# Ten smaller loads per head, three places for normalised probabilities, another place for the scores, and weights loaded in quarters, in a fused layer of attention and feed-forward

## What was changed

- The loads of a head go from five DMAs to ten (q in two, k in four, v in four). V gets its own semaphores: the first scores of a head wait for q and k alone, the first product with V waits for V.
- Normalised probabilities `pn` have three places in place of two, so VectorE waits for the transposing DMA of three rows ago and not of two rows ago.
- In SBUF `sfb` (scores) and `ptb` (turned probabilities) swap places. In the second half `sfb` lay over `cst` and `stg`, which the projections use until their end; `ptb` lies there now. VectorE's wait ahead of its first evacuation for the last casts and for the last V to be turned is gone (for both halves); the first transposing DMA waits for the last casts.
- Weights are loaded in quarters (1024 columns) in place of halves (2048 columns). In `feed_forward`, from the fifth piece of V1 on, each quarter is loaded as soon as the gate or up product that read its place is done; before, the whole piece waited for the last up product of the pair.
- `xb_in` moves by 2 KB.

```diff
--- before.py
+++ after.py
@@ -49,7 +49,8 @@
 NV2, NX = 2, 3
 NC8 = 8
 NB = 8
-NHP = 5
+NHP = 10
+NPN = 3
 
 
 def make_consts():
@@ -79,7 +80,7 @@
 
 def w_landed(W):
 
-    return 32 * (W // NW + 1)
+    return 64 * (W // NW + 1)
 
 
 def is_qk(u):
@@ -133,12 +134,13 @@
         self.vns_out = sem("vns_out")
 
         self.kv_ring = Ring(ctx, nc, f"kv{hf}_", 2)
+        self.v_ring = Ring(ctx, nc, f"v{hf}_", 2)
         self.s_mm = sem("s_mm")
         self.s_ev = sem("s_ev")
         self.bias_ok = sem("bias_ok")
         self.exp_ok = sem("exp_ok")
         self.pn_ok = sem("pn_ok")
-        self.pt_ring = Ring(ctx, nc, f"pt{hf}_", 2)
+        self.pt_ring = Ring(ctx, nc, f"pt{hf}_", NPN)
         self.o_mm = sem("o_mm")
         self.o_ev = sem("o_ev")
         self.ao_ring = Ring(ctx, nc, f"ao{hf}_", 2)
@@ -318,16 +320,17 @@
             kv = [over((64 + 8 * (hf + 1) * b) * KB, f"kv{hf}_{b}", [128, 4 * n]) for b in range(2)]
             o = 64 + 16 * (hf + 1)
             qb = over(o * KB, f"qb{hf}", [128, 2 * 2 * T])
-            pt = over((o + 8) * KB, f"ptb{hf}", [128, 2 * (n // 128) * 256])
+            sf = over((o + 8) * KB, f"sfb{hf}", [128, 2 * n], F32)
             o += 8 + 8 * (hf + 1)
-            pn = over(o * KB, f"pn{hf}", [128, 2 * n])
-            sf = over((136 if hf else o + 4) * KB, f"sfb{hf}", [128, 2 * n], F32)
+            pn = [over((o + b * 2 * (hf + 1)) * KB, f"pn{hf}_{b}", [128, n]) for b in range(2)]
+            pn.append(over((158 if hf else o + 4) * KB, f"pn{hf}_2", [128, n]))
+            pt = over((136 if hf else o + 6) * KB, f"ptb{hf}", [128, 2 * (n // 128) * 256])
             return kv, qb, pt, pn, sf
 
         ATT = [att(hf) for hf in range(NH)]
         ao = over(156 * KB, "ao", [128, 2 * 512])
 
-        xb_in = over(108 * KB, "xb_in", [128, D], F32)
+        xb_in = over(110 * KB, "xb_in", [128, D], F32)
         xnb = over(136 * KB, "xnb", [128, D])
         xst = over(144 * KB, "xst", [128, 2 * KH])
 
@@ -425,18 +428,18 @@
                 else:
                     e.wait_ge(h.f_mm, TCH * (w - W_WO + 1))
 
-            def load_half(hf, w, k, src):
+            def load_quarter(hf, w, k, src):
                 W = hf * W_ALL + w
-                o = w_at(W) + KH * k
-                e.dma_start(wr[:, o:o + KH], src[:, KH * k:KH * (k + 1)]
+                o = w_at(W) + RANK * k
+                e.dma_start(wr[:, o:o + RANK], src[:, RANK * k:RANK * (k + 1)]
                             ).then_inc(w_ring.sem(W), 16)
 
             def load_w(hf, w, src):
                 W = hf * W_ALL + w
                 if W >= NW:
                     wait_w_free(W)
-                for k in range(2):
-                    load_half(hf, w, k, src)
+                for k in range(4):
+                    load_quarter(hf, w, k, src)
 
             def unit_src(w):
                 n, j = UNITS[w // 2]
@@ -451,7 +454,8 @@
                 e.wait_ge(h.sum_ok, 5 * (v + 1))
                 for w, k, p in ((2 * u, 0, 2), (2 * u + 1, 1, 4), (2 * u, 1, 6), (2 * u + 1, 0, 7)):
                     e.wait_ge(h.p_mm, NP * v + p)
-                    load_half(hf, w, k, unit_src(w))
+                    for r in (2 * k, 2 * k + 1):
+                        load_quarter(hf, w, r, unit_src(w))
 
             def load_u2(hf, c):
                 h = HS[hf]
@@ -474,6 +478,7 @@
                             ).then_inc(h.v2_ring.sem(oc), 16)
 
             for hf in range(NH):
+                h = HS[hf]
                 for w in range(4):
                     if hf == 0 and w % 2 == 0:
                         en = 5 if w == 0 else 7
@@ -483,9 +488,18 @@
                 for u in range(2, NU):
                     load_unit(hf, u)
                 for p in range(IC // 2):
-                    load_w(hf, W_V1 + p, v1_d[128 * p:128 * (p + 1), :])
-                    load_u2(hf, 2 * p)
-                    load_u2(hf, 2 * p + 1)
+                    src = v1_d[128 * p:128 * (p + 1), :]
+                    if p < NW:
+                        load_w(hf, W_V1 + p, src)
+                        load_u2(hf, 2 * p)
+                        load_u2(hf, 2 * p + 1)
+                        continue
+                    for k in range(4):
+                        c = 2 * (p - NW) + k // 2
+                        e.wait_ge((h.g_mm, h.u_mm)[k % 2], c + 1)
+                        load_quarter(hf, W_V1 + p, k, src)
+                        if k % 2:
+                            load_u2(hf, 2 * p + k // 2)
                 for oc in range(DC):
                     load_w(hf, W_WO + oc, wo_d[128 * oc:128 * (oc + 1), :])
                     load_v2(hf, oc)
@@ -569,17 +583,20 @@
                 h = HS[hf]
                 if part == 0 and n >= 2:
                     e.wait_ge(h.o_mm, 4 * (n - 1))
-                if part == 3 and n == H - 1:
+                if part == 6 and n == H - 1:
                     e.wait_ge(h.vns_out, 16 * H)
-                if part == 0:
-                    dst, src = qT(hf, n), qsp_d[n, :, :, hf * T:(hf + 1) * T]
-                elif part < 3:
-                    dst, src = kT(hf, n)[:, part - 1, :], ksp_d[n, :, part - 1, 0:span(hf)]
+                if part < 2:
+                    dst, src = qT(hf, n)[:, part, :], qsp_d[n, :, part, hf * T:(hf + 1) * T]
+                elif part < 6:
+                    c, w = part % 2, span(hf) // 2
+                    a = w * ((part - 2) // 2)
+                    dst, src = kT(hf, n)[:, c, a:a + w], ksp_d[n, :, c, a:a + w]
                 else:
-                    t = span(hf) // 256
-                    a = t * (part - 3)
+                    t = span(hf) // 512
+                    a = t * (part - 6)
                     dst, src = vN(hf, n)[:, a:a + t, :], vsp_d[n, :, a:a + t, :]
-                e.dma_start(dst, src).then_inc(h.kv_ring.sem(n), 16)
+                ring = h.kv_ring if part < 6 else h.v_ring
+                e.dma_start(dst, src).then_inc(ring.sem(n), 16)
 
             def turn_p(hf, f):
                 h = HS[hf]
@@ -589,10 +606,11 @@
                 e.wait_ge(h.pn_ok, f + 1)
                 if x >= 2:
                     e.wait_ge(h.o_mm, x - 1)
-                o = (f % 2) * span(hf)
+                if f == 0:
+                    e.wait_ge(h.cast_ok, 2 * NU)
                 e.dma_start_transpose(
                     ptV(hf)[:, x % 2, 0:tiles(hf, i), q:q + 128],
-                    ATT[hf][3][:, o:o + w]).then_inc(h.pt_ring.sem(f), 16)
+                    ATT[hf][3][f % NPN][:, 0:w]).then_inc(h.pt_ring.sem(f), 16)
 
             def store_o(hf, x):
                 h = HS[hf]
@@ -655,8 +673,9 @@
                             store_o(hf, (s - 12) // 4)
                         if 2 <= s < 2 + NHP:
                             load_head(hf, 1, s - 2)
-                        if 8 <= s % 16 < 8 + NHP and 1 <= s // 16 < H - 1:
-                            load_head(hf, s // 16 + 1, s % 16 - 8)
+                        n, part = divmod(s - 8, 16)
+                        if part < NHP and 1 <= n < H - 1:
+                            load_head(hf, n + 1, part)
                 if hf == 0:
                     store_x(NT - 1, 1)
                 store_o(hf, NXV - 1)
@@ -789,7 +808,7 @@
                             wait_bank_read(e, hf, last_use(q))
                         e.wait_ge(consts_in, 16 * 3)
                     if i == 0 and b == 0:
-                        e.wait_ge(h.kv_ring.sem(m), NHP * h.kv_ring.landed(m))
+                        e.wait_ge(h.kv_ring.sem(m), 6 * h.kv_ring.landed(m))
                     if x >= 2:
                         e.wait_ge(h.s_ev, x - 1)
                     e.matmul(pss[:, o:o + w], qT(hf, m)[:, 0, 128 * i:128 * (i + 1)],
@@ -809,6 +828,8 @@
                         e.wait_ge(h.o_ev, x)
                     else:
                         wait_bank_read(e, hf, last_use(5))
+                    if j == 0:
+                        e.wait_ge(h.v_ring.sem(m), 4 * h.v_ring.landed(m))
                     n = tiles(hf, 2 * j + 1)
                     for d in range(2):
                         for t in range(n):
@@ -1078,8 +1099,6 @@
                     e.wait_ge(h.s_mm, x + 1)
                     if x == 0:
                         wait_projected(e, hf)
-                        e.wait_ge(h.cast_ok, 2 * NU)
-                        e.wait_ge(h.stg_ring.sem(NU - 1), stage_read(NU - 1))
                     e.tensor_scalar(sfb[:, so:so + w], pss[:, (x % 2) * 512:(x % 2) * 512 + w],
                                     0.0, None, op0=ALU.add, op1=ALU.max,
                                     accum_out=mx[:, (f % 2) * 4 + b:(f % 2) * 4 + b + 1]
@@ -1099,9 +1118,9 @@
                     e.wait_ge(h.exp_ok, f + 1)
                     e.reciprocal(linv[:, f % 4:f % 4 + 1], lsum[:, f % 4:f % 4 + 1])
                     e.drain()
-                    if f >= 2:
-                        e.wait_ge(h.pt_ring.sem(f - 2), h.pt_ring.landed(f - 2))
```

(4 more changed lines are left out.)

## What the kernel has to compute

```python
N_HEADS, HEAD_DIM, ROTARY_DIM = 16, 256, 64
def layer(x):                                  # x: (B, S=2048, D=4096)
    xn = layernorm(x)                          # eps 1e-5, no affine part
    q, k, v = [(xn @ w.T).reshape(B, S, 16, 256) for w in (wq, wk, wv)]
    q, k = rope(q), rope(k)                    # the first 64 of 256 features
    aw = where(causal, einsum('bqhd,bkhd->bhqk', q, k), -1e9) / sqrt(256)
    attn = einsum('bhqk,bkhd->bqhd', softmax(aw), v).reshape(B, S, D) @ wo.T
    P = xn @ U1                                # 4096 -> 1024
    gate, up = split(P @ V1 + b1)              # 1024 -> 2 * 11008
    ffn = (silu(gate) * up) @ U2 @ V2 + b2     # 11008 -> 1024 -> 4096
    return x + attn + ffn
```

## Where the time went without the edit

| what | value |
|---|---|
| time, median of 3 runs | 6378.07 us (6352.34 to 6545.87) |
| time of the profiled execution | 6343.14 us |
| its span on the slowest core | 6341.6 us (the eight cores: 6292.1 to 6341.6 us) |
| TensorE busy (matmul) | 5961.6 us, 94% |
| VectorE busy | 2983.2 us, 47% |
| ScalarE busy | 1542.7 us, 24% |
| GpSimd busy | 514.9 us, 8% |
| mean granted TensorE clock, slowest core | 0.979 |
| transposing DMAs `ptb<-pn` | 256, 4.3 us median from issue to landing, 27.6 us at most |
| software DMA queue (weights) | 137088 packets, 43.5% of 16 engines |
| hardware DMA queue (the rest) | 539472 packets, 24.2% of 16 engines |

### One profiled run, no edit

One profiled execution on the slowest core, in us unless ns is written; L12 is line 12 of the kernel. 1 busy time (PEld: TensorE's weight loads), 2 busy tenths in 40 slices (PEclk: granted clock), 3 DMA queues, 4 the chain that ended last, 5 costly groups with the idle time before them and its releaser, 6 DMA issues.

```text
span 6341.6 us, 79813 instructions; the slowest of 8 cores (6292.1 to 6341.6 us)
## 1 busy us (share of the span) xinstructions
PE 5961.6 (94%) x28547; PEld 2827.2 (45%) x29120; DVE 2983.2 (47%) x5029; ACT 1542.7 (24%) x1886; POOL 514.9 (8%) x956
## 2 busy tenths in 40 slices
PE   6999999978988899999999999998989989899999
PEld 3444444434444344444444444443444444444444
DVE  6556565535545454100355565653655655552000
ACT  4111111124444343000011111112444434440000
POOL 0000000000000001001000000000000000000000
PEclk8999999999999999999999999999999999999999
DMA  7676766657668677676666666666576666667776
GB/s 172 116 116 115 120 114 116 116 112 124 123 132 157 130 139 152 155 161 137 125 116 116 117 113 120 117 116 117 105 133 130 133 124 122 124 119 158 136 135 116
DMA packets 676943, 808.14 MB, mean 127 GB/s; under 512 B 447440, under 2 KB 480336, under 8 KB 671952
## 3 DMA queue, kind: packets, MB, share of 16 engines
q0 software_dynamic: 137088, 437.32, 43.5%
q1 hardware_dynamic: 539472, 365.69, 24.2%
HBM read 1034.59 MB, written 109.05 MB: 180 GB/s over the span
## 4 chain that ended last, share of the span: by engine, by line
PE 79%; DMA 10%; DVE 3%; SPq 2%; issue 2%; DVEq 1%; ACT 1%; ACTq 0%; POOL 0%; POOLq 0%; another core or an unknown queue 0%
PE pb L773 39%; PE psf L915 14%; DMA ptb<-pn 8%; PE psz L879 6%; PE psu L852 6%; PE psg L852 5%; PE psf L925 3%; PE pso L816 3%; DVE pn L1104 1%; PE pss L795 1%; PE pss L800 1%; SPq L613 1%; DVEq L1101 1%; DMA vns<-stg 1%; DMA kv<-vsp 1%
## 5 line engine op out<-in xcount | busy, mean ns | idle before, releaser
L773 PE MATMUL pb<-xs,ssum_b 128*128 128x512 bf16 x5395 | 1204.7, 379 | 9.6 <-DVE ssum_b L1013 3.7
L915 PE MATMUL psf<-ot,wr 128*128 128x512 bf16 x4019 | 900.9, 379 | 4.1
L879 PE MATMUL psz<-act,u2r 128*128 128x512 bf16 x2676 | 705.2, 385 | 141.0 <-DVE zacc L1140 99.5
L773 PEld LDWEIGHTS pb<-xs,ssum_b 128*128 128x128 bf16 x5504 | 538.3, 98 | 653.9 <-issue 5.2
L773 PE MATMUL pb<-xs,wr 128*128 128x512 bf16 x3260 | 731.0, 379 | 5.3 <-DMA wr<-wqkv 0.9
L852 PE MATMUL psu<-pT,wr 128*128 128x512 bf16 x2687 | 653.9, 384 | 3.3 <-issue 0.2
L852 PE MATMUL psg<-pT,wr 128*128 128x512 bf16 x2671 | 649.5, 383 | 6.7 <-DMA wr<-v 2.5
L1140 DVE TENSOR_TENSOR zacc<-zacc,psz 128x512 f32<-128x512 f32 x640 | 440.0, 687 | 452.6 <-PE psz L879 436.4
L773 PE MATMUL pb<-xs,ssum_a 128*128 128x512 bf16 x2760 | 622.8, 380 | 10.0 <-DVE xs L963 5.6
L915 PEld LDWEIGHTS psf<-ot,wr 128*128 128x128 bf16 x4096 | 400.8, 98 | 483.3
L1282 ACT ACTIVATE s_sb<-pb 128x512 f32<-128x512 f32 x416 | 246.2, 592 | 1351.4 <-PE pb L773 1351.4
(11 more groups left out here) (67 smaller groups left out, 4801.7 us busy)
## 6 DMA issues: line engine op xcount, KB each, us to landing
wr<-wqkv POOLq DMA_DIRECT2D x384, 512.0 KB, 6.3
wr<-v POOLq DMA_DIRECT2D x172, 512.0 KB, 14.7
wr<-wo POOLq DMA_DIRECT2D x128, 512.0 KB, 12.2
u2r<-u POOLq DMA_DIRECT2D x172, 256.0 KB, 11.1
xres<-xt SPq DMA_DIRECT2D x64, 512.0 KB, 10.8
out<-outs SPq DMA_DIRECT2D x64, 512.0 KB, 6.8
x_in<-x SPq DMA_DIRECT2D x16, 1024.0 KB, 9.7
qsp<-stg SPq DMA_DIRECT2D x32, 512.0 KB, 6.6
```

The costliest lines, as they stand in the source:

```text
L773: ins = e.matmul(bank(q), w[:, 128 * ic:128 * (ic + 1)], xop(p)[:, ic, :], start=(ic == 0 and p not in (2, 3)), stop=(ic == 15), skip_grou ...
L879: ins = e.matmul(psz[:, o:o + 512], u2r[:, w:w + 128], act[:, a:a + 512], start=(c == cs[0]), stop=(c == cs[-1]))
L915: e.matmul(psf[:, p:p + 512], wr[:, w_at(W) + 128 * ic:w_at(W) + 128 * (ic + 1)], otv[:, ic, 512 * tc:512 * (tc + 1)], start=(ic == 0), st ...
```

## A guess before measuring

TensorE was taken to bound the kernel; gains of 57 + 90 + 30 = 177 us, shaded to 145 us, took about 6360 us to 6215 us, range 6130 to 6320 us.

## On the chip

New time over old: 1.0397, so slower.

The changed kernel is slower. It took 6612.17 and 6621.15 us, 1.0397 of the kernel before (95% interval 1.0344 to 1.045). Two more runs took 6860.2 and 7126.79 us because the cores of one die or both ran at a lower granted clock; such executions occur with every kernel here, and every time, ratio and profile line in this text comes from executions, or from cores, without it.

The account below looks back on a forecast made before the run.

Parts of the forecast that it names:

- the one that left waits for weights out of the sum: Feed-forward stages: the sum held only gains, 57 + 90 + 30 = 177 us, with smaller loads only in the shading.
- the sum: Feed-forward stages: 57 us start waits, 90 us other waits and 30 us clock make 177 us, shaded to 145 us.
- That TensorE bounds the stages: Both feed-forward stages: TensorE is busy 1121 of 1257 us and 1324 of 1450 us, with about 262 us idle.
- VectorE's waits for the transposing DMA stand behind its waits: Feed-forward stages: VectorE is late mostly because it waits itself, 197.4 us before normalising for the transposing DMA.
- the two thirds that were forecast: VectorE before normalising: the third place for probabilities removes two thirds of its 197.4 us wait for the transposing DMA.
- the two waits at a stage's start, 57 us: TensorE's single waits of 30.3 and 26.7 us, from VectorE's wait for the last V; nearly all removed.
- the other waits give back 90 us: TensorE's waits for sums and scores (158 us) and turned probabilities (39.3 us): 45% of these 197 us return.
- the clock 30 us: Feed-forward stages: with fewer stalls about a third of the 93 us lost to the clock comes back.
- the low clock costs 93 us: Feed-forward stages: granted clock of 0.96 and 0.97 costs about 50 + 43 us; a third comes back.
- quarters and ten-piece heads might slow the transposing DMAs: Strongest contrary case: slower transposing DMAs double the 39.3 us wait for turned probabilities.
- smaller loads mean more transfers in the same queues: DMA queues: a reason, with one late turn still holding the product with V, to shade 177 us to 145 us.
- its other outcome: Strongest contrary case: slower transposing DMAs and waits for weights eat the relief; the kernel ends near 6400 us.

Follow-up runs that it names:

- the attention part alone: Changed kernel with all weight loads as before (halves, whole piece released at once, U2 behind it): ratio 0.9862 to the kernel before, profiled execution 6274.1 us.

## Afterwards

### Why the prediction was wrong

The forecast was 6215 us (6130 to 6320), faster than before; measured were 6612 and 6621 us, slower by 4.0% (3.4 to 4.5%). The step that failed is the one that left waits for weights out of the sum.

**The main cause.** In the feed-forward stage the last two quarters of every second piece of V1 are issued behind a load of U2, and that load waits for the `z` products which TensorE does right before the block of features that needs the piece. TensorE waits there for all four quarters, though the first block reads only two. Its waits for V1 were 416.0 us in all, 38 of them 8.3 to 15.1 us long, where it waited 2.5 us before. With only the order changed back (four quarters, then U2) these waits were 12.5 us and the kernel took 6290.66 us. With the order left and a wait of its own for each pair of quarters, they were 26.7 us and the kernel took 0.9862 of the time before. With only the weight part of the change (quarters, their early release, U2 between them) the kernel took 6601.91 us.

**How the 278.0 us come together.** The span grew from 6341.6 to 6619.6 us. The V1 waits add 416.0 - 2.5 = 413.5 us. The waits behind VectorE, for turned probabilities and at a stage's start took 39.3 + 99.5 + 85.2 + 30.3 = 254.3 us before and 7.8 + 24.7 + 17.1 = 49.6 us after, 204.7 us less; those for V and the first `z` sums are 11.7 + 6.2 - 4.6 = 13.3 us less. That leaves 195.5 us. The remaining 82.5 us are put down to the lower clock, by subtraction. Two estimates from the traces bear this out. TensorE's busy time times the missing share of the clock, summed over windows of 1 us through both stages, is 49 us before and 140 us after, 91 us more. And within 12 us behind the 38 waits it is 83 us: behind one of 11.3 us the granted clock was 0.50 for 3.8 us and 0.68 for 3.5 us more, which lost 3.0 us, and the others lost 1.3 to 3.0 us. The Trainium skill ("TensorE: Matmul & The Clock Gate", "HAM oscillation — how this bites in real kernels") describes this pattern, a wait for a DMA ahead of each tile that makes each one start at the low clock; the trace agrees, with a clock of 0.50 to 0.56 in the first 3 us behind each of the 38 waits.

**Step by step.**
- *That TensorE bounds the stages and that VectorE's waits for the transposing DMA stand behind its waits*: right. With the attention part of the change alone VectorE's 197.4 us fell to 24.1 us, more than the two thirds that were forecast; with the third place taken away again it was 178.1 us, and TensorE's waits behind VectorE rose from 34.4 to 85.1 us and from 27.9 to 65.1 us.
- *That the two waits at a stage's start, 57 us, are nearly all removed*: both are gone, but not all of their time. With the attention part alone the first stage has a wait of 14.9 us for its first turned probabilities in place of the 30.3 us, and the second stage one of at most 5.6 us behind VectorE in place of the 26.7 us.
- *That the other waits give back 90 us and the clock 30 us, shaded to 145 us in all*: too much, and incomplete. With the attention part alone the span fell by 69.1 us (6341.6 to 6272.5). TensorE's waits behind VectorE fell from 184.7 to 62.3 us, but that for turned probabilities rose from 39.3 to 57.4 us, and a wait for K of 82.8 us appeared. The forecast had no term for the ten pieces being issued one to a slot, which puts the last piece of K three slots later and behind one more transposing DMA. With two pieces to a slot that wait was 4.9 us and the ratio 0.9779. That is near the forecast ratio, but by other terms: the waits for turned probabilities were 88.5 us, and the clock gave back only some 17 us (span 122.9 us shorter, waits 105.8 us shorter).
- *That the low clock costs 93 us, of which a third comes back*: mis-sized. The 93 us take the mean clock of whole windows, with the idle time in them, which the clock does not lengthen (and the windows were shifted: in the stages' own ones TensorE was idle 289 us, not 262). On busy time the loss before was an estimated 49 us (windows of 1 us, as above), and with the attention part alone it was 45 us.
- *That quarters and ten-piece heads might slow the transposing DMAs*: they did not. From issue to landing these took 4.3 us in the median before and with the attention part alone, and 3.9 us in the changed kernel.
- *That smaller loads mean more transfers in the same queues, and that waits for weights might eat the relief and end near 6400 us*: this step failed. The sum has no term for such waits beyond the shading, and its other outcome looked for them in the speed of transfers. Measured were 416.0 us of them. Each load of a quarter was not slower than one of a half: 12.5 us from issue to landing in the median for V1, where halves took 14.7 us. The harm lay in the order of GpSimd's queue, and the diff showed it: a load that waits for `z` moved ahead of half a piece that TensorE needs at once. The kernel before had a wait of 45.17 us in the same queue with nothing needed behind it.
- *That gains and losses simply add up, as in the sum*: also wrong. The attention part alone saves 69.1 us of span, the weight part alone costs 258.8 us, both together cost 278.0 us. While TensorE waits for V1, VectorE and the SyncE queue catch up by themselves, so the relief brings nothing there (with the weight part alone, and two places, VectorE waited 1.4 us for the transposing DMA, where it had waited 197.4); nor does the early release of quarters, since GpSimd is blocked at the load of U2 when it could use it (in the changed kernel 38 waits there, 2349.2 us, against two waits, 50.2 us, for a gate or up product).

### What to carry to other kernels

When loads are cut into pieces that go out earlier, read the issuing queue in program order: for each piece, which wait now stands ahead of it, when the consumer passes the point that ends this wait, and when it needs the piece. A finer load only helps if the consumer waits for as little as it reads; pieces that are waited for as a whole come with the last one. Spreading the same loads over more slots of a queue also moves the last piece later, here by three slots and 82.8 us of waits.

### What the runs showed of the hardware

- The issue of a transposing DMA on SyncE's queue took 1.38 us in the median, but up to 17.9 us before the change. With the attention part alone one took 12.36 us, and the load of K behind it was issued only at its end. Why some are slow stays open.
- Cutting the weight loads in two raised the packets of the software queue from 137088 to 240192 and lowered its share of the engines from 43.5% to 41.9% (of a longer span: 2759 and 2774 us of 16 engines' time, the same). GpSimd's busy time rose by 376 us. With the four quarters issued ahead of U2, TensorE's waits for V1 were 12.5 us, so this longer issuing did little harm.
- Behind a wait of 11.3 us for V1 the granted clock was 0.50, the 1.2 GHz level, for 3.8 us and back at 1.00 within about 8 us, which cost 3.0 us beside the wait. Over the 38 waits of 8.3 to 15.1 us this cost was 1.3 to 3.0 us each, 2.2 us in the mean (estimates from windows of 3 us).
